# Pair sums over all four heads in one GpSimd operation, with new places for the pieces of work

## The edit

GpSimd's pair sum and quad sum each become one operation of 128x2048 instead of two of 128x1024. The joined pair sum waits for all four heads of its second step; the counters that the other engines wait for count one per sum. Place 1 now follows the whole pair sum, and so does place 2. The tables of places for the steady units (`PE_AT`, `ACT_AT`, `DVE_AT`, `POOL_AT`, `SP_AT`) are set anew; those of the first unit stay. GpSimd's and VectorE's tables are shown whole, of the others three lines.

```diff
@@ -49,40 +49,40 @@
-PE_AT = {"T0": (0, 2), "T1": (0, 2), "Q0a": (2, 0), "Q0b": (2, 0), "Q1a": (2, 1), "Q1b": (2, 1), "M0": (3, 1),
-         "C1b": (14, 2), "C2a": (15, 0), "C2b": (16, 1), "C3a": (16, 2), "C3b": (18, 0), "C4a": (18, 2),
+PE_AT = {"T0": (0, 2), "T1": (0, 2), "Q0a": (2, 0), "Q0b": (2, 0), "Q1a": (2, 1), "Q1b": (3, 0), "M0": (3, 0),
+         "C1b": (14, 2), "C2a": (15, 0), "C2b": (16, 1), "C3a": (16, 1), "C3b": (18, 0), "C4a": (18, 1),
...
-DVE_AT = {"zs3": (1, 0), "z_agg": (1, 0), "turn1": (1, 1), "recip1": (2, 0), "M0": (3, 0), "scale1": (3, 1),
-          "y0": (6, 0), "M1": (7, 0), "y1": (7, 0), "st01": (7, 1), "st23": (7, 1), "y_agg": (7, 1), "M2": (11, 0),
-          "M3": (14, 0), "xs01": (15, 1), "xs23": (16, 1), "turn0": (17, 1), "x_agg": (18, 0), "M4": (18, 1),
-          "recip0": (19, 1), "scale0": (21, 1), "M5": (22, 0), "D0": (25, 0), "zs0": (25, 0), "N": (26, 0),
-          "M6": (26, 1), "D1": (28, 0), "D2": (29, 0), "zs1": (29, 1), "zs2": (30, 1), "D3": (30, 1), "M7": (31, 0)}
+DVE_AT = {"zs3": (0, 1), "z_agg": (1, 0), "turn1": (1, 1), "recip1": (2, 0), "M0": (3, 0), "scale1": (3, 1),
+          "y0": (6, 0), "y1": (7, 0), "M1": (7, 1), "st01": (7, 1), "st23": (7, 1), "y_agg": (7, 1), "M2": (10, 1),
+          "M3": (14, 0), "xs01": (14, 1), "xs23": (16, 1), "turn0": (18, 0), "x_agg": (18, 0), "M4": (19, 0),
+          "recip0": (19, 1), "scale0": (21, 1), "M5": (22, 0), "D0": (25, 0), "zs0": (25, 1), "N": (26, 0),
+          "M6": (26, 1), "D1": (29, 0), "D2": (29, 0), "zs1": (29, 1), "M7": (30, 1), "zs2": (30, 1), "D3": (31, 0)}
...
-POOL_AT = {"z_pow": (0, 0), "diag0": (0, 1), "zg": (1, 2), "diag1": (2, 1), "zo": (2, 2), "y_pow": (3, 2),
-           "diag2": (3, 2), "low_Q": (4, 0), "res": (5, 0), "low_K": (5, 1), "x1a": (5, 2), "diag3": (6, 0),
-           "diag4": (7, 2), "x1b": (8, 1), "diag5": (10, 0), "x_pow": (10, 1), "diag6": (11, 2), "quad5": (12, 0),
-           "diag7": (13, 1), "quad6": (14, 0), "x2": (15, 0)}
+POOL_AT = {"z_pow": (0, 0), "diag0": (1, 0), "diag1": (1, 1), "zg": (1, 2), "zo": (2, 1), "y_pow": (3, 2),
+           "diag2": (4, 0), "low_Q": (4, 0), "res": (4, 1), "low_K": (5, 1), "diag3": (5, 1), "x1a": (5, 2),
+           "diag4": (7, 1), "x1b": (8, 2), "x_pow": (10, 0), "diag5": (10, 0), "quad5": (11, 2), "diag6": (11, 2),
+           "quad6": (13, 2), "diag7": (14, 0), "x2": (15, 0)}
...
@@ -472,7 +472,7 @@
         def quads_until(r, n):
 
             quads = QUADS[quad_engine[r]]
-            return 2 * (n * len(quads) + quads.index(r) + 1)
+            return n * len(quads) + quads.index(r) + 1
 
         def row(i):
             return rows[:, i:i + 1, :].to_broadcast([P, TJ, D])
@@ -810,7 +810,7 @@
             def denominators(n, k):
                 m, r = sums[k]
                 if r is None:
-                    pe.wait_ge(pairs_made, 2 * (n * PAIRS + m) + 2)
+                    pe.wait_ge(pairs_made, n * PAIRS + m + 1)
                 else:
                     pe.wait_ge(quads_made[quad_engine[r]], quads_until(r, n))
                 begin, end = (0, first_dens) if k < first_dens else (first_dens, DENS)
@@ -1206,7 +1206,7 @@
                         dve.wait_ge(mask_made, (n + 1) * PIECES)
                     wait(dve, pv_done, s - PR + 1)
                     if s % 2 == 0:
-                        wait(dve, pairs_made, 2 * (s // 2 - 1))
+                        wait(dve, pairs_made, s // 2 - 1)
                 at = (n % 2) * KT + i % KT
                 for e in range(2):
                     j = 2 * half + e
@@ -1216,7 +1216,7 @@
 
             def quad_half(n, r, half):
                 heads = slice(2 * half, 2 * half + 2)
-                dve.wait_ge(pairs_made, 2 * (n * PAIRS + 2 * r + 1) + half + 1)
+                dve.wait_ge(pairs_made, n * PAIRS + 2 * r + 2)
                 dve.tensor_tensor(pairs[:, 1, heads], pairs[:, 0, heads], pairs[:, 1, heads], ALU.add) \
                     .then_inc(quads_made["dve"], 1)
 
@@ -1501,25 +1501,21 @@
                     gp.wait_ge(x_shifted, f + 1)
                     gp.tensor_tensor(z[:], z[:], x_res, ALU.add).then_inc(out_made, 1)
 
-            def pair(m, half):
-                gp.wait_ge(masked, HG * (2 * m + 1) + 2 * half + 2)
-                if half == 0 and m >= 2:
+            def pair(m):
+                gp.wait_ge(masked, HG * (2 * m + 2))
+                if m >= 2:
                     n, before = divmod(m - 2, PAIRS)
                     if before // 2 in quad_engine and before % 2 == 0:
                         gp.wait_ge(quads_made[quad_engine[before // 2]], quads_until(before // 2, n))
                     else:
                         gp.wait_ge(den_done, n * DENS + den_of[before] + 1)
                 a = (2 * m) % PR
-                heads = slice(2 * half, 2 * half + 2)
-                gp.tensor_tensor(pairs[:, m % 2, heads], probs[:, a, heads], probs[:, a + 1, heads], ALU.add) \
+                gp.tensor_tensor(pairs[:, m % 2], probs[:, a], probs[:, a + 1], ALU.add) \
                     .then_inc(pairs_made, 1)
 
             def quad(n, r):
-                for half in range(2):
-                    heads = slice(2 * half, 2 * half + 2)
-                    gp.wait_ge(pairs_made, 2 * (n * PAIRS + 2 * r + 1) + half + 1)
-                    gp.tensor_tensor(pairs[:, 1, heads], pairs[:, 0, heads], pairs[:, 1, heads], ALU.add) \
-                        .then_inc(quads_made["pool"], 1)
+                gp.wait_ge(pairs_made, n * PAIRS + 2 * r + 2)
+                gp.tensor_tensor(pairs[:, 1], pairs[:, 0], pairs[:, 1], ALU.add).then_inc(quads_made["pool"], 1)
 
             gp.memset(minus_half[:], -0.5).then_inc(half_made, 1)
             gp.memset(ident[:], 0.0).then_inc(consts_made, 1)
@@ -1542,8 +1538,8 @@
                 n = u.n
                 for m in range(PAIRS):
                     for place in range(3):
-                        if place and u.att:
-                            pair(n * PAIRS + m, place - 1)
+                        if place == 1 and u.att:
+                            pair(n * PAIRS + m)
                         for tag in u.at(POOL_STEPS, (m, place)):
                             name, c = of(tag, u.prep)
                             if tag[:4] == "quad":
```

More of the change, by code:

```diff
@@ L42 @@
 QUADS = {"pool": (5, 6), "dve": ()}
-PE_AT = {"T0": (0, 2), "T1": (0, 2), "Q0a": (2, 0), "Q0b": (2, 0), "Q1a": (2, 1), "Q1b": (2, 1), "M0": (3, 1),
[9 rows of a table removed]
-ACT_AT = {"sign0": (1, 0), "T0": (1, 1), "z_eps": (1, 1), "T1": (1, 1), "copy1": (1, 1), "Q0": (2, 0),
[6 rows of a table removed]
-DVE_AT = {"zs3": (1, 0), "z_agg": (1, 0), "turn1": (1, 1), "recip1": (2, 0), "M0": (3, 0), "scale1": (3, 1),
[4 rows of a table removed]
-POOL_AT = {"z_pow": (0, 0), "diag0": (0, 1), "zg": (1, 2), "diag1": (2, 1), "zo": (2, 2), "y_pow": (3, 2),
[3 rows of a table removed]
-SP_AT = {"vg1": 0, "rows0": 0, "q1": 0, "cols1": 1, "k1_0": 1, "k1_1": 1, "k1_2": 1, "rows1": 2, "cols2": 7,
[3 rows of a table removed]
+PE_AT = {"T0": (0, 2), "T1": (0, 2), "Q0a": (2, 0), "Q0b": (2, 0), "Q1a": (2, 1), "Q1b": (3, 0), "M0": (3, 0),
[9 rows of a table added]
+ACT_AT = {"T0": (1, 0), "sign0": (1, 0), "T1": (1, 0), "z_eps": (1, 1), "copy1": (2, 0), "Q0": (2, 0), "Q1": (3, 0),
[6 rows of a table added]
+DVE_AT = {"zs3": (0, 1), "z_agg": (1, 0), "turn1": (1, 1), "recip1": (2, 0), "M0": (3, 0), "scale1": (3, 1),
[4 rows of a table added]
+POOL_AT = {"z_pow": (0, 0), "diag0": (1, 0), "diag1": (1, 1), "zg": (1, 2), "zo": (2, 1), "y_pow": (3, 2),
[3 rows of a table added]
+SP_AT = {"rows0": 0, "q1": 0, "cols1": 0, "vg1": 1, "k1_0": 1, "k1_1": 1, "k1_2": 1, "rows1": 6, "cols2": 7,
[3 rows of a table added]
 PE_FIRST = {"N.1": (0, 2), "T0.2": (1, 0), "T1.2": (1, 1), "K0a.2": (1, 1), "K0b.2": (1, 1), "M2.0": (1, 2),
```

## The computation

```python
h = jnp.maximum(_layernorm(x, axis=-1), 0.0)
allowed = (adj > 0) | (jnp.swapaxes(adj, 1, 2) > 0) | eye
qkv = h @ Wqkv.T + bqkv
q, k, v = (heads(t) for t in jnp.split(qkv, 3, axis=-1))
scores = jnp.einsum('bhqd,bhkd->bhqk', q * scale, k)
scores = jnp.where(allowed[:, None], scores, -jnp.inf)
attn = jax.nn.softmax(scores, axis=-1)
ctx = jnp.einsum('bhqk,bhkd->bhqd', attn, v)
attn_out = merged(ctx) @ Wo.T + bo
y = _layernorm(h + attn_out, ln1_g, ln1_b)
ff = jax.nn.relu(y @ W1.T + b1) @ W2.T + b2
out = x + _layernorm(y + ff, ln2_g, ln2_b)
```

## The kernel as it stood

| | before |
|---|---|
| median of three runs | 4087.56 us |
| profiled execution, time | 4087.57 us |
| profiled execution, span | 4085.7 us |
| TensorE matmul (PE) busy | 3893.3 us, 95% |
| VectorE (DVE) busy | 3292.5 us, 81% |
| ScalarE (ACT) busy | 3074.0 us, 75% |
| GpSimd (POOL) busy | 3442.6 us, 84%, 1737 instructions |
| granted TensorE clock, mean | 0.988 of full speed |
| chain that ended last | PE 66%, DVE 16%, ACT 9%, issue 4%, POOL 1% |

### One profiled run, no edit

The page is one execution under the profiler, slowest core; times in us unless marked ns, Lnnn a source line. Parts: engine busy times, 40 slices in busy tenths (PEclk is TensorE's granted clock), DMA queues, the critical chain, the costliest instruction groups (busy, mean ns, idle before and its releaser), DMA issues.

```text
span 4085.7 us, 62795 instructions
## 1 busy us (share of the span) xinstructions
PE 3893.3 (95%) x22148; PEld 1674.1 (41%) x22148; DVE 3292.5 (81%) x5620; ACT 3074.0 (75%) x5698; POOL 3442.6 (84%) x1737
## 2 busy tenths in 40 slices
PE   6799999999999999999999999999999999999996
PEld 3234444444444434444434444434444444333333
DVE  3688888888888888888888888888888888888873
ACT  5687777877777887777787777777777877667762
POOL 3688988889888888888888988888988889888785
PEclk9999999999999999999999999999999999999998
DMA  7644364434534446334554335533354443523200
GB/s 214 200 151 128 103 165 142 126 122 129 159 120 133 128 134 174 107 110 134 149 158 128 114 104 159 167 123 120 120 156 139 129 124 120 149 91 96 88 21 16
DMA packets 441947, 526.03 MB, mean 129 GB/s; under 512 B 22305, under 2 KB 352033, under 8 KB 441633
## 3 DMA queue, kind: packets, MB, share of 16 engines
q1 hardware_dynamic: 441632, 522.02, 43.1%
HBM read 404.50 MB, written 117.44 MB: 128 GB/s over the span
## 4 chain that ended last, share of the span: by engine, by line
PE 66%; DVE 16%; ACT 9%; issue 4%; DMA 2%; POOL 1%; SPq 1%; DVEq 0%; POOLq 0%; ACTq 0%
PE ctx_ps L837 20%; PE slot L807 15%; DVE probs L1214 12%; PE bank L877 10%; PE den_ps L820 8%; ACT slot L1119 6%; PE bank L773 4%; PE bank L868 3%; PE bank L781 2%; DVE mask L1195 2%; PE bank L851 2%; ACT cols_sign L989 1%; DMA adj_cols<-in_adj 1%; PE bank L753 1%; POOL pairs L1514 1%
## 5 line engine op out<-in xcount | busy, mean ns | idle before, releaser
L1214 DVE TENSOR_TENSOR probs<-slot,mask 128x512 f32<-128x512 f32 x4096 | 2569.2, 682 | 636.2 <-ACT slot L1119 595.9
L1514 POOL TENSOR_TENSOR pairs<-probs 128x1024 f32<-128x1024 f32 x1024 | 2418.0, 2376 | 430.0 <-DVE probs L1214 417.0
L1119 ACT ACTIVATE slot<-slot 128x512 f32<-128x512 f32 x4096 | 2155.7, 586 | 810.1 <-PE slot L807 803.4
L807 PE MATMUL slot<-q_stack,k_stack 128*128 128x512 f16 x4096 | 1232.7, 384 | 94.5 <-DVE probs L1214 86.1
L837 PE MATMUL ctx_ps<-probs,v_sb 128*32 128x512 f32 x8192 | 994.8, 604 | 0.0
L807 PEld LDWEIGHTS slot<-q_stack,k_stack 128*128 128x128 f16 x4096 | 356.8, 97 | 1113.6 <-DVE probs L1214 710.6
L868 PE MATMUL bank<-yT,w_sb 128*128 128x512 f32 x1024 | 510.2, 602 | 9.4 <-ACT yT L1068 1.2
L877 PE MATMUL bank<-w_sb,mlp 128*128 128x256 f32 x2048 | 495.4, 383 | 0.6 <-DVE mask L1195 0.4
L820 PE MATMUL den_ps<-pairs,ones 128*32 128x512 f32 x3584 | 462.8, 595 | 5.6 <-POOL pairs L1514 5.6
L877 PEld LDWEIGHTS bank<-w_sb,mlp 128*128 128x128 f32 x2048 | 382.6, 190 | 98.7 <-issue 26.4
L837 PEld LDWEIGHTS ctx_ps<-probs,v_sb 128*32 128x32 f32 x8192 | 217.7, 110 | 451.3 <-issue 354.0
(11 more groups left out here) (105 smaller groups left out, 2330.3 us busy)
## 6 DMA issues: line engine op xcount, KB each, us to landing
adj_cols<-in_adj SPq DMA_DIRECT2D x256, 512.0 KB, 3.6
adj_rows<-in_adj SPq DMA_DIRECT2D x256, 512.0 KB, 4.7
qk_dram<-mlp SPq DMA_DIRECT2D x64, 512.0 KB, 4.4
q_stack<-qk_dram SPq DMA_DIRECT2D x256, 128.0 KB, 4.2
k_stack<-qk_dram SPq DMA_DIRECT2D x56, 512.0 KB, 7.7
yT<-in_x SPq DMA_DIRECT2D x33, 512.0 KB, 3.9
qk_dram<-mlp SPq DMA_DIRECT2D x64, 256.0 KB, 2.5
y<-h_dram SPq DMA_DIRECT2D x32, 512.0 KB, 5.5
```

What stands on the lines that cost most here:

```text
L807: pe.matmul(slots[half][:, e, :], k_stack[:, h, kt * P:(kt + 1) * P], q_stack[:, h, :], start=True, stop=True).then_inc(scored, 1)
L1119: act.activation(slots[half][:, e, :], slots[half][:, e, :], ACT.Exp, scale=EXP_SCALE) \
L1214: dve.tensor_tensor(probs[:, s % PR, j, :], slots[half][:, e, :], mask[:, at, :], ALU.mult) \
L1514: gp.tensor_tensor(pairs[:, m % 2, heads], probs[:, a, heads], probs[:, a + 1, heads], ALU.add) \
```

## Measured

Faster: a run takes 0.61% less time than it did.

The kernel after takes 4065.2 us (median of four runs, 4062.06 to 4068.83) against 4087.8 us before (median of four, 4085.94 to 4094.91): ratio 0.9939, 95% interval 0.9926 to 0.9951. It is 22.6 us faster. The profiled execution after has a span of 4067.1 us; 18.6 us less than before.

What follows compares the result with a forecast made beforehand. The prediction took TensorE to bound the kernel where the change acts. It summed 4087.6 + 13 us for longer VectorE waits - 9 us for new places and fewer waits to about 4092 us, range 4062 to 4125.

Steps and rivals of the forecast that it cites:

- TensorE bounds the kernel, and a better order can win at most 1.8% of the middle: TensorE, busy 122.96 of 125 us mid-run with unchanged work: order can win about 1.8% there plus the end's holes.
- The new places and fewer waits should give back about 9 us: Gain from the new tables of places and fewer waits between engines: about 9 us off the forecast time.
- With operations twice as long the scaling's wait doubles, 13 us of it on the path: VectorE's context scaling, waiting 0.63 us each for GpSimd: doubled wait costs 40 us of VectorE, perhaps 13 us reaching TensorE.
- 576 operations fewer save 115 us of GpSimd time, little of it on the path: GpSimd's pair and quad sums: 512 and 64 fewer operations, about 115 us less GpSimd time, little on the path.
- A joined sum ends up to 2.2 us later; most of this fits: GpSimd's sum waits for four masked heads, ending up to 2.2 us later; consumed over 3.9 us after its last input.
- The way to the other side: New places close a fifth of roughly 90 us of TensorE's holes, giving 4070 us; chance of faster 0.33.

## Looking back

### Why the prediction was wrong

The prediction was 4092 us, slower by 4 us; the kernel became faster by 22.6 us, to 4065.2 us.

**The main cause.** The new places of the pieces, with GpSimd's new order, make the gain, and more than all of it; joining costs a part of it again. With all new places and GpSimd's work in the order of the kernel after, but still in sums of two heads, the kernel took 4056.0 us, 33.7 us less than the kernel before beside it (4089.7 us). Two more runs divide this. The new places of TensorE, ScalarE and VectorE alone, with GpSimd's work untouched, took 4071.0 us, 18.7 us less than before; 4.6 us of that lie in a shorter last unit that the kernel after doesn't have. GpSimd's and the DMA queue's new places pay only with the new order: with pieces still standing between the two halves of a sum, all new places took 4078.0 us (4089.5 before beside it), as in the last unit of a graph GpSimd waited 3.05 us for an adjacency load with half a sum undone, and such units took 123.6 us in place of 121.4. Joining costs some 10 us against the kernel at 4056.0 us (0.26% by the ratios 0.9939 and 0.9913, whose intervals overlap by a little), and on the old places joining alone took 4097.7 us against 4089.5 us.

**"TensorE bounds the kernel, and a better order can win at most 1.8% of the middle."** The bound held and was read from the wrong figure. The prediction took TensorE's idle time, 2 us of each 125, as all that there is to win. That idle time was 192.4 us of the execution before and 190.7 us after. TensorE's busy time fell instead, from 3893.3 to 3876.4 us for the same 22148 matmuls, since a matmul that waits while the one before it drains is recorded as busy: in the second MLP matmul two started 235 and 320 ns after the one ahead of them in place of 216 ns, with no gap in the records. That wait, for a bank held by a mask piece, is worth 2.8 us of busy time, as joined sums on the old places show (492.6 us in place of 495.4); with the new order of TensorE's own pieces the group fell to 482.7 us. The Trainium skill, Perfetto Trace Analysis, section Identifying the Most-Contended Engine, says that matmul busy time is a poor measure of how close TensorE is to its limit, as matmuls are pipelined. This trace agrees: 95% busy in both kernels, and 16.9 us of difference within it.

**"The new places and fewer waits should give back about 9 us."** This is the term that failed: it had the right sign and was far too small. It was a guess beside the sum, and new places and order together measured 33.7 us. Middle units went from 121.9 to 121.3 us. First units of a graph went from 123.3 us before to 121.3 us with halves in the new order: over the six of them ScalarE had waited 8.7 us for adjacency columns to land before, 11.9 us with the queue's places as before and the other engines' new, and 1.3 us with the queue's new places too.

**"With operations twice as long the scaling's wait doubles, 13 us of it on the path."** The wait is real: a scaling that started 1.03 us after a GpSimd sum of half the heads, with 1.33 us of it left, took 1.88 us in place of 0.68. The Trainium skill, SBUF — State Buffer, section Who interferes with whom, says that a VectorE instruction with two SBUF inputs contends with a GpSimd instruction that reads SBUF, the later one being blocked; the rows agree, and the masking, with one input in PSUM, keeps its 682 ns in both kernels. But in the middle units a joined sum isn't running at that place, as it waits for the masking that stands just ahead of the scaling. So the wait went instead of doubling: the scaling's mean fell from 1308 to 709 ns, and a cost of 13 us became a small gain. On the old places joined sums took the wait away as well (median 682 ns), and a middle unit took 121.60 us against 121.77; over 32 units that is 5 us by my estimate. On the new places it is worth nothing: a middle unit takes 121.24 us with halves, where the scaling is held up (mean 1304 ns), and with joined sums, where it isn't. Both moves of x_pow, a GpSimd operation of 128x4, around the pair sum, meant to take the block away and to bring it back, did neither, and the kernels took 4093.1 us (before 4089.5) and 4063.7 us (after 4065.2).

**"576 operations fewer save 115 us of GpSimd time, little of it on the path."** Right in kind. A joined sum was estimated at 4553 ns and took 4561; GpSimd's busy time fell by 81 us, as consecutive operations had overlapped in the records. None of it was needed: the fastest kernel of the study has GpSimd busy 3446.8 us.

**"A joined sum ends up to 2.2 us later; most of this fits."** The direction was right, and the cost was put at nothing. TensorE's denominators waited 22.0 us for pair sums over the middle 3125 us, against 4.9 us before and 1.7 us with halves in the new order. With joined sums on the old places TensorE was idle 206.2 us, 13.8 us more than before. In first units of a graph, joined sums take 122.0 us and halves 121.3 us. Of the 10.5 us between the spans of these two kernels, 4.2 us are in first units, 2.3 us in the last four units and 4.1 us in the first two. The last two figures aren't firm. They come from units in which the granted clock fell, and it differed between executions: 0.90 in the very first unit with joined sums and 0.93 with halves, 0.97 and 0.99 in the first of the last four. With x_pow moved, the kernel with joined sums had 0.91 and 0.99 there, and took 3.3 us less for its first two units and 1.6 us less for its last four.

**The way to the other side**, at 4070 us by places that close TensorE's holes, named the right lever and not the right place: the holes stayed. That its time came near is luck, as it is the sum of a larger gain from places and order and a cost of joining.

What stays open: which single places make what is left of a middle unit's gain (0.53 us between starts of the scaling, of which joining alone makes 0.17); how GpSimd's places, its new order and the queue's places share the rest of the gain; and what a scaling behind a long sum would cost.

### What to carry to other kernels

Where a change renews a whole static schedule beside a small edit, cost the schedule as a change of its own, unit by unit: the spacing of one operation that stands once in each unit showed 0.5 us that no busy share or idle time did. Don't take TensorE's idle time as the most that a better order can win. Joining two operations also moves the work that stood between them, and makes the consumer wait for the last input of both: so first try the new order with the operations still apart, which here was the faster kernel (4056.0 us against 4065.2 us).

### What the hardware showed

- Two GpSimd sums of 128x1024 back to back take 4.66 to 4.70 us, one of 128x2048 takes 4.53 us undisturbed: joining saves 0.15 us a pair, less than the 199 ns of a 128x4 operation.
- A scaling on VectorE that starts while a GpSimd operation runs takes 0.55 us more than what is left of that operation: 1.88 us with 1.33 us left, 2.48 us with 1.94 us left, 2.62 us with 2.07 us left.
- The wait for SBUF goes both ways: a joined sum that starts 0.15 us after a scaling takes 4.91 us, 0.38 us more than one by itself.
